# One block for the first write, the gated products and the second write, with products by chunk of four tiles and half of the weights

**Profile.** How to read it: one execution, slowest core, us unless ns; L and a number is a source line. 1 busy time by engine, 2 the same in 40 slices (tenths; PEclk the granted TensorE clock), 3 DMA queues, 4 the chain that set the end, 5 groups by cost and what they waited for, 6 DMA issues and landing times. The chain is left out here.

```text
span 2516.3 us, 37012 instructions
## 1 busy us (share of the span) xinstructions
PE 2202.4 (88%) x11560; PEld 1807.4 (72%) x11560; DVE 1299.9 (52%) x1750; ACT 1048.0 (42%) x1584; POOL 945.7 (38%) x623
## 2 busy tenths in 40 slices
PE   4899959999967998599999399993299999998999
PEld 3777746666646887488888399992288888887887
DVE  4777736777746987411111256764744444444222
ACT  2444426888865876411111256654221222222111
POOL 0111116999966775000000178773422222222111
PEclk8899977999987998799999699996699999999999
DMA  3678742333325663522222558776555555555343
GB/s 132 188 244 255 223 115 74 101 101 100 96 62 194 227 225 150 184 67 68 75 75 58 188 210 309 295 272 210 173 179 174 191 179 176 185 173 175 126 147 100
DMA packets 202446, 407.46 MB, mean 162 GB/s; under 512 B 15411, under 2 KB 130867, under 8 KB 175493
## 3 DMA queue, kind: packets, MB, share of 16 engines
q1 hardware_dynamic: 202372, 406.53, 49.1%
HBM read 271.73 MB, written 134.48 MB: 161 GB/s over the span
## 5 line engine op out<-in xcount | busy, mean ns | idle before, releaser
L2266 PE MATMUL s_psF<-s_f_wh,s_f_xh 128*128 (+1 forms) x1024 | 400.3, 391 | 68.3 <-DVE s_f_wl L2294 68.3
L2267 PE MATMUL s_psF<-s_f_wl,s_f_xh 128*128 (+1 forms) x1024 | 399.8, 390 | 0.0
L2268 PE MATMUL s_psF<-s_f_wh,s_f_xl 128*128 (+1 forms) x1024 | 399.5, 390 | 0.0
L2278 DVE TENSOR_TENSOR s_f_xl<-s_f_xr,s_f_xh 128x2048 fp32r<-128x2048 f32 x64 | 146.7, 2293 | 423.6 <-ACT s_f_xh L2237 423.6
L941 POOL TENSOR_TENSOR s_a_pl<-s_a_pf,s_a_ph 128x1024 fp32r<-128x1024 f32 x128 | 302.1, 2393 | 22.4 <-ACT s_a_pf L906 22.3
L2266 PEld LDWEIGHTS s_psF<-s_f_wh,s_f_xh 128*128 128x128 f32 x1024 | 193.1, 189 | 109.5 <-issue 69.1
L851 DVE TENSOR_REDUCE s_a_mx<-s_psS 128x1 f32<-128x512 f32 (+7 forms) x256 | 185.1, 754 | 120.0 <-PE s_psS L781 119.6
L1850 POOL TENSOR_TENSOR s_w_yl<-s_w_y,s_w_yh 128x1024 fp32r<-128x1024 f32 x32 | 76.0, 2401 | 452.6 <-ACT s_w_yh L1779 452.6
L2220 POOL TENSOR_TENSOR s_f_q<-s_f_q,s_f_sz 128x512 f32<-128x512 f32 x64 | 85.6, 1338 | 425.6 <-DVE s_f_q L2284 425.6
L2245 ACT ACTIVATE s_f_wh<-s_f_q 128x512 f32 (+1 forms) x64 | 40.4, 632 | 445.7 <-PE s_psF L2268 398.4
L2267 PEld LDWEIGHTS s_psF<-s_f_wl,s_f_xh 128*128 128x128 f32 x1024 | 193.2, 189 | 40.1
(11 more groups left out here) (283 smaller groups left out, 5396.4 us busy)
## 6 DMA issues: line engine op xcount, KB each, us to landing
s_f_xr<-xnT SPq DMA_DIRECT2D x64, 1024.0 KB, 6.8
s_q_xt<-xT SPq DMA_DIRECT2D x16, 1024.0 KB, 7.7
s_q_xc<-xP SPq DMA_DIRECT2D x16, 1024.0 KB, 9.7
hsD<-s_q_hs SPq DMA_DIRECT2D x16, 1024.0 KB, 4.9
s_w_hin<-hsD SPq DMA_DIRECT2D x16, 1024.0 KB, 5.0
hs<-s_w_res SPq DMA_DIRECT2D x16, 1024.0 KB, 3.9
mlpT<-s_m_mo SPq DMA_DIRECT2D x16, 1024.0 KB, 5.7
s_w_y<-mlpT SPq DMA_DIRECT2D x16, 1024.0 KB, 6.6
```

The lines of the kernel that those rows point to most:

```text
L2266: pe.matmul(psF[p][:], xh[:, p, kt], rh, start=(kt == 0), stop=False)
L2267: pe.matmul(psF[p][:], xh[:, p, kt], rl, start=False, stop=False)
L2268: mm = pe.matmul(psF[p][:], xl[:, p, kt], rh, start=False, stop=(kt == KD - 1))
L2278: dve.tensor_tensor(xl[:, p], xr[:, p], xh[:, p], ALU.subtract).then_inc(x_lo, 1)
```

**Starting point.**

| what | before |
|---|---|
| median of three runs | 2513.02 us |
| profiled execution | 2518.05 us, span 2516.3 us |
| TensorE (PE) busy | 2202.4 us, 88% |
| VectorE (DVE) busy | 1299.9 us, 52% |
| ScalarE (ACT) busy | 1048.0 us, 42% |
| GpSimd (POOL) busy | 945.7 us, 38% |
| HBM read / written | 271.73 / 134.48 MB |

**Task.**

```python
hidden = rat_write(hidden, attn_out, attn_wod_w, attn_wab_w, attn_wab_b, attn_du_w, attn_du_b)  # first write
mlp_in = rat_read(hidden, mlp_read_w, mlp_read_g, mlp_read_b, 2)       # y = einsum(x, W), normalised over H
g_in, u_in = mlp_in[..., :H], mlp_in[..., H:]
gate = jnp.einsum('bli,oi->blo', g_in, mlp_in_w[0])                    # 512 -> 2048
up = jnp.einsum('bli,oi->blo', u_in, mlp_in_w[1])                      # 512 -> 2048
mlp_out = jax.nn.silu(gate) * up
hidden = rat_write(hidden, mlp_out, mlp_wod_w, mlp_wab_w, mlp_wab_b, mlp_du_w, mlp_du_b)        # second write

def rat_write(res, y, wod_w, wab_w, wab_b, du_w, du_b):
    o_d = y @ wod_w.T                         # 520 outputs
    A_B = y @ wab_w.T + wab_b                 # 112 outputs
    delta = softplus(o_d[..., H:] @ du_w.T + du_b)
    A_neg = -softplus(A_logit)
    A_bar = exp(delta * A_neg)
    B_bar = (A_bar - 1.0) / (A_neg - 1e-5) * B_proj
    return hs * A_full + out * B_full         # A_full, B_full: A_bar and B_bar with the skip column added
```

**Change tried.**

- The first write, the products and the second write become three sets of functions that run in one block; the engines no longer meet between them. Every tile of SBUF in them gets a fixed address in a map of zones (`S` for raw data, `W` for weights, `XB`, `XA` for two chunks of split reads, `E` for the rest), and waits on semaphores guard each place that is used again. The set-up block of the first write stays.
- The products go by half of the weights (eight pieces, all kept split), within it by chunk of four tiles, within it by piece: 64 units as before, written out without a loop. Two chunks of split reads are held in place of all four, so each read is loaded and split once per half, twice in all. Gate and up side have two PSUM banks each in place of four. One unit's result is stored at a time (512 floats a partition, two buffers) in place of four units' at once.
- Inside the tail of the first write: four tiles of reads and two pieces of weights are loaded and split, and unit 0 runs before the last tile's reads are transposed.
- Inside the last eight units: the second write's weights are loaded and split, and its first tile loaded and split.

```diff
-        build_write1(nc, io, k)
-        build_mlp(nc, io, k)
-        build_write2(nc, io, k)
+        build_middle(nc, io, k)
...
+def build_middle(nc, io, k):
...
+    w1 = build_write1(nc, io, k, zone)
+    mlp = build_mlp(nc, io, k, zone, w1)
+    w2 = build_write2(nc, io, k, zone, mlp)
+    with nc.Block() as block:
+        @block.sync
+        def _(sp):
+            w1["sync"](sp, lambda i: mlp["sync_ahead"](sp, i))
+            mlp["sync"](sp, w2["sync_ahead"], w2["load_y"])
+            w2["sync"](sp)
...
 # steps(): the hook after(i) runs behind the i-th step past the last tile
+        if after is not None and s >= tiles:
+            after(s - tiles)
...
 # build_mlp
+        ahead = {UNITS - 8: (0,), UNITS - 7: (1,), UNITS - 6: (2, 3), UNITS - 5: (4,), UNITS - 4: (5,), UNITS - 3: (6, 7)}
...
+        def load_weights(sp, m):
+            if m >= 2:
+                sp.wait_ge(w_lo, m - 1)
+            else:
+                sp.wait_ge(w1["o_mm"], TILES)
+            sp.dma_start(wraw[:, m % 2].rearrange("p t j -> p (t j)"), io["wmlp"][m]).then_inc(w_in[m % 2], 16)
...
+        def scalar_ahead(act, i):
+            if i == 0:
+                hi_x(act, 0)
+                hi_w(act, 0)
+            if i == 1:
+                hi_x(act, 1)
+                hi_w(act, 1)
+            if i == 2:
+                hi_x(act, 2)
+                hi_x(act, 3)
+
+        def gpsimd_ahead(pool, i):
+            if i == 1:
+                lo_x(pool, 0)
+                lo_w(pool, 0)
+                lo_x(pool, 1)
+                lo_w(pool, 1)
+            if i == 2:
+                lo_x(pool, 2)
+                lo_x(pool, 3)
+
+        def unit(pe, u):
+            half, chunk, m = parts(u)
+            xh, xl = xs[chunk % 2]
+            if chunk == 0:
+                pe.wait_ge(w_lo, KS * half + m + 1)
+            if m == 0:
+                pe.wait_ge(x_lo, CH * (u // KS + 1))
+            if u == 0:
+                pe.wait_ge(w1["res_ok"], C * TILES)
+                pe.wait_ge(w1["t_ev"], 4 * TILES)
+            for side, bank, done, freed in ((0, psG, mm_g, sil_ok), (1, psU, mm_u, mo_ok)):
+                if u >= 2:
+                    pe.wait_ge(freed, u - 1)
+                for i in range(KH):
+                    kt = side * KH + i
+                    for a, b in ((w[m][0], xh), (w[m][0], xl), (w[m][1], xh)):
+                        mm = pe.matmul(bank[u % 2][:], a[:, kt], b[:, :, kt], start=(i == 0 and a is w[m][0] and b is xh),
+                                       stop=(i == KH - 1 and a is w[m][1]))
+                mm.then_inc(done, 1)
+
+        def tensor_ahead(pe, i):
+            if i == 2:
+                unit(pe, 0)
+
+        def sync(sp, load_w2, load_y):
+            for m in range(2, 4):
+                load_weights(sp, m)
+            for u in range(UNITS):
+                if u + 4 < KS:
+                    load_weights(sp, u + 4)
+                if u < UNITS - KS and 1 <= u % KS <= CH:
+                    load_reads(sp, CH * (u // KS + 1) + u % KS - 1)
+                if 0 <= u - (CHUNKS - 1) * KS + 1 < KS:
+                    load_weights(sp, KS + u - (CHUNKS - 1) * KS + 1)
+                for i in ahead.get(u + 1, ()):
+                    load_w2(sp, i)
+                if u == UNITS - 3:
+                    load_y(sp)
+                half, chunk, m = parts(u)
+                sp.wait_ge(mo_ok, u + 1)
...
+                sp.dma_start(dst, mo[:, u % 2].rearrange("p (t j) -> p t j", j=P)).then_inc(mo_out[u % 2], 16)
+            for p in range(2):
+                sp.wait_ge(mo_out[p], 16 * UNITS // 2)
...
+            for u in range(UNITS):
+                act.wait_ge(mm_g, u + 1)
+                if u >= 2:
+                    act.wait_ge(mo_ok, u - 1)
+                act.activation(sil[:, u % 2], psG[u % 2][:], ACT.Silu).then_inc(sil_ok, 1)
+                if u + 4 < KS:
+                    hi_w(act, u + 4)
+                if u < UNITS - KS and 1 <= u % KS <= CH:
+                    hi_x(act, CH * (u // KS + 1) + u % KS - 1)
+                if 1 <= u - (CHUNKS - 1) * KS < KS:
+                    hi_w(act, KS + u - 1 - (CHUNKS - 1) * KS)
+                if u == CHUNKS * KS:
+                    hi_w(act, KM - 1)
+                for i in ahead.get(u, ()):
+                    hi_w2(act, i)
+                if u == UNITS - 2:
+                    hi_y(act, 0)
+                    hi_y(act, 1)
```

More of the change, by code:

```diff
@@ L71, in turn, with steps @@
         return self.reg * (per // ring) + (self.off // ring * per + extra)
-def steps(eng, tiles, depth, unroll, body, peel=0):
+def steps(eng, tiles, depth, unroll, body, peel=0, start=0, after=None):
     head = -(-max(depth, peel) // unroll) * unroll
     turns = (tiles - head) // unroll
-    for s in range(head):
+    for s in range(start, head):
         body(Step(None, s, tiles), s % unroll, lambda d, s=s: 0 <= s - d < tiles)
@@ L142, in allocators, with shelf, put, banks @@
     return sb, ps, sem
+def shelf(nc, tag, start, end):
+    at = start
+    def put(name, shape, dt=F32):
+        nonlocal at
+        handle = nc.alloc_sbuf_tensor_at(tag + name, shape, dt, offset=at)
+        at += -(-4 * math.prod(shape[1:]) // 32) * 32
+        assert at <= end, (tag, name, at, end)
+        return handle
+    return put
+def banks(nc, tag, *named):
+    with ExitStack() as c:
+        return [c.enter_context(nc.psum_tensor(tag + name, shape, F32)) for name, shape in named]
 def spread(ap, *dims):
@@ L960, in build_write1 @@
         du = sb("w_du", [S0, H])
+        spf = sb("w_spf", [P, KD * 2 * HD + HD])
+        pick = sb("w_pick", [NH, KH, P])
+        pa = sb("w_pa", [P, 2, 1 + NW])
+        yraw = sb("w_y", [P, KH * P])
+        yh = sb("w_yh", [P, KH, P], F32R)
+        yl = sb("w_yl", [P, KH, P], F32R)
+        sb = shelf(nc, "s3_", zone["S"], zone["S"] + 4 * zone["slot"] // 2)
+        ypart = sb("w_yp", [P, 2, 2, KH * P])
+        rr = sb("w_rr", [NH, B, L])
+        sb = shelf(nc, "s3_", zone["XB"], zone["XA"])
+        hin = sb("w_hin", [P, 2, D])
+        t = sb("w_t", [P, C, H])
+        ab = sb("w_ab", [P, C - 1, H])
+        sb = shelf(nc, "s3_", zone["E"], zone["end"])
+        res = sb("w_res", [P, 2, D])
+        g = sb("w_g", [P, 2, C - 1, H])
+        hT = sb("w_hT", [P, KD, P])
+        yn = sb("w_yn", [P, 2, H])
+        gT = sb("w_gT", [P, 2, 2, KH * P])
+        sp_ = sb("w_sp", [P, H + NA])
+        gate = sb("w_gate", [P, 5, NA])
+        dlT = sb("w_dlT", [S0, P])
+        nst = sb("w_nst", [P, 2, 6])
+        nmv = sb("w_nmv", [P, 2, 2])
+        nsc = sb("w_nsc", [P, 2, 2])
         one_c = sb("w_one", [P, 1])
         eps_c = sb("w_eps", [P, 1])
[L963 to L965 removed]
         gam = sb("w_gam", [P, 2 * KH])
         bet = sb("w_bet", [P, 2 * KH])
[L968 to L972, removed]
+        psA, psB, psD, psX, psT0, psT1, psR = banks(
+            nc, "s3_", ("w_psA", [P, 512]), ("w_psB", [P, 512]), ("w_psD", [P, 512]), ("w_psX", [P, 512]),
+            ("w_psT0", [P, 512]), ("w_psT1", [P, 512]), ("w_psR", [P, 2, 512]))
+        psT = [psT0, psT1]
         psL = psT[1][0:S0, 0:P]
         with ExitStack() as c:
[L977 removed]
+            sb = shelf(nc, "s3_", zone["XA"], zone["E"])
+            _, _, sem = allocators(nc, c, "s3_")
             PT = 2
@@ L1532, in build_write2, with sync, body @@
-def build_write2(nc, io, k):
+        def sync(sp, after):
+            def body(s, p, live):
+                q = 1 - p
+                if live(0):
+                    if (s - 2).exists():
+                        sp.wait_ge(o_ok, count(s - 2, 1, 1))
+                    sp.sem_inc(k["settled"], 1)
+                    b_, kt_ = place(s)
+                    for half in range(2):
+                        src = io["oT"][half].rearrange("(g p) t -> p g t", p=P)
+                        sp.dma_start(ypart[:, p, half].rearrange("p (g j) -> p g j", j=P),
+                                     src[:, ds(b_ * KH, KH), ds(kt_ * P, P)]).then_inc(o_in[p], 16)
+                if live(1):
+                    if (s - 3).exists():
+                        sp.wait_ge(t_ok, count(s - 3, C, C))
+                    sp.sem_inc(k["settled"], 1)
+                    if (s - 3).exists():
+                        sp.wait_ge(res_ok, count(s - 3, C, SKIP))
+                    sp.sem_inc(k["settled"], 1)
+                    sp.dma_start(hin[:, q], io["hsD"][ds((s - 1).at(P), P), :]).then_inc(h_in[q], 16)
+                if live(3):
+                    sp.wait_ge(res_ok, count(s - 3, C, C))
+                    sp.sem_inc(k["settled"], 1)
+                    sp.dma_start(io["hs2"][ds((s - 3).at(P), P), :], res[:, q]).then_inc(st_out[q], 16)
+                if live(5):
+                    sp.wait_ge(g_ev, count(s - 5, 2, 2))
+                    sp.sem_inc(k["settled"], 1)
+                    sp.dma_start(io["giT"][ds((s - 5).at(), 1)].rearrange("o p f -> (o p) f"),
```

(282 more changed lines are left out.)

1356 lines of the change are left out of this document (525 added, 831 removed).

**Effect.** The kernel now needs 2.3% less time.

The changed kernel took 2456.36 us (median of four, 2449.66 to 2459.1) against 2514.07 us for the kernel before: ratio 0.9765, interval 0.9732 to 0.9799, 57.7 us less. The profiled execution took 2459.1 us, its span is 2457.4 us.

What follows compares the result with a forecast made beforehand. The prediction took TensorE to bound the gated products and the change to remove its waits at two seams: 2513 - 19 (first seam) - 40 (second seam) = 2454 us, range 2440 to 2474.

Steps and rivals of the forecast that it cites:

- The products themselves stay as they are.: Gated products: the 1,536 matmuls are kept, 64 units of 5.44 us or 348 us, with second loads and splits hidden under them.
- Second seam, 40 us forecast: Between products and second write: TensorE's 38.8 us wait goes under the last eight units and full clock continues; net 40 us.
- The half clock at its start: Start of the second write: some 6 us at 0.47 us a matmul, worth 3 us, to become full clock.
- The 1 to 2 us allowed for a late second tile: Second write: its second tile, loaded only behind the last product's store, may cost 1 to 2 us.
- First seam, 19 us forecast: Between first write and products: splitting reads and weights inside the tail ends the products near 1371 us, 19 us sooner.
- Unit 0 was forecast at 1010 us: Tail of the first write: unit 0 can start behind the last read product, about 1010 us.
- unit 2 at 1032: Start of the products: weights 2 and 3 load late, behind unit 0, which puts unit 2 at about 1032 us.
- Unit 0 was to run at the slow clock: Tail of the first write: unit 0, starting at about 1010 us, runs at the slow clock.
- from there 62 units of 5.44 us: Products from unit 2 at about 1032 us: 62 units of 5.44 us end near 1371 us.
- The strongest rival in the prediction: Products: each engine's single order with two raw buffers stalls TensorE about 1 us per unit; 2514 us; within 0.5% 0.02, slower 0.02.
- Weights 2 and 3 are loaded only when the last store of the first write has landed.: First seam: these loads wait for the first write's last store, now behind unit 0, putting unit 2 at about 1032 us.

**Why the prediction was right, and where it missed.**

The kernel became faster because TensorE no longer stands still while the next stage loads and splits its operands. This is the main cause, and the runs show it. There are two such places, called seams: the first between the first write and the gated products, the second between the products and the second write. With the second seam alone put back (the second write's weights and first tile loaded behind the last product) the kernel took 2500.32 us, with the first alone put back 2469.81 us, and with both 2508.94 us, 0.9994 of the kernel before (0.9975 to 1.0012), against 2456.36 us for the change. The rest of the change, taken together, gains or costs nothing measurable. A unit below is four tiles by one weight piece: 24 matmuls and one silu, 5.44 us, 64 in all; units 0 to 31 use the first half of the weights and the others the second, and the change of halves is where one follows the other.

- **The products themselves stay as they are.** Right but for one place. TensorE again needs 20 us for 90 matmuls, and the 16 further loads and splits of reads lie under it except at the change of halves, below.
- **Second seam, 40 us forecast.** Right in its mechanism and nearly in size. From the start of the last product to that of the first matmul behind it, 39.16 us became 0.24, and the second write's own stretch fell by 3.0 us: 41.9 us in all. The half clock at its start had been put at 3 us, and its first tile took 14.21 us in place of 17.10. The 1 to 2 us allowed for a late second tile did not come: its first matmul followed without a wait. TensorE waited 0.33 and 1.20 us later, before the third and the fourth tile, where before it had waited 0.74 us before the fourth. The wait itself is the cause and not the meetings of the engines: in one block, with the loads put back, TensorE waited 38.0 us.
- **The clock's part of it.** In the run with that seam put back the granted clock is 0.50 of full speed (1.2 GHz) in the 5 us behind the wait; after the change it is 1.00. The Trainium skill, page "TensorE: Matmul & The Clock Gate", section "What's actually happening", says that the array is clocked at 1.2 GHz when it has been idle and at 2.4 GHz when it is busy. The traces agree here, 0.47 us a matmul behind the wait before the change and 0.30 without one after it.
- **First seam, 19 us forecast.** Mis-sized: 15.7 us counted from the last read product. Unit 0 was forecast at 1010 us and came at 1009.0, unit 2 at 1032 and came at 1030.25. Unit 0 was to run at the slow clock; only eight of its 24 matmuls did (a step of 0.43 us from start to start, the others 0.23), and this cost nothing, as unit 2 was bound by its weights. What failed is the step "from there 62 units of 5.44 us" to an end near 1371 us. The sum is itself loose, as 62 units are 337.3 us and end at 1369.3; and from unit 2's first matmul to the start of the last one it took 342.4. The excess is about 5 us, in two pieces. TensorE had waited 7.54 us, so nine matmuls behind that ran at a step of 0.43 instead of 0.23 us, some 2 us. And it waited 2.97 us before unit 31, the last of the first half of the weights. The forecast put such losses at nothing, though the products before lost 8 us: some 2.4 at half clock at their start, and 4.4 in three waits for split reads (1.35, 1.52 and 1.50 us, before the second to fourth unit). In the changed order those three are gone, and the two pieces above stand in their place.
- **The wait near the change of halves.** The strongest rival in the prediction was that the fixed order of silu and splits on each engine, with two raw buffers, would stall TensorE in every unit. It did so once in 64 units, near the change of halves, where reads and weights are both renewed: behind the silu of unit 28 ScalarE stood 6.97 us before the load of a read tile, the silu of unit 29 came behind that split, and unit 31, which needs the bank that this silu empties, waited for it. The lag had grown over units before. The queue holds each read load behind a weight load that waits for a split two pieces back: the four read loads were issued at 1158.85, 1167.01, 1176.31 and 1185.57 us, up to 9.3 us apart against 5.44 for a unit, and the two PSUM banks hid this until unit 31. This is read from the trace; no run here changed that order. The price was 3 us and not 59. In the five other runs of this order the same wait was 3.00 to 3.88 us, with half clock behind it.
- **"Weights 2 and 3 are loaded only when the last store of the first write has landed."** Only half of it. These are the weights that units 2 and 3 need. With the two loads ahead of the wait for the landing the wait before unit 2 was still 6.7 us, and the kernel took 2455.78 us. With the loads ahead of the issue of that last store, which waits for transposes placed behind unit 0, it was 0.99 us, and the kernel took 2442.42 us; of that gain the trace shows 5.9 us between the last read product and the last gated one.

The total (2454 forecast, 2456.36 measured) came closer than its terms, and that is partly luck: the first seam gave 3 us less than forecast, the second 2 us more, and the traces differ by 1.2 us in the stretch where TensorE's instructions did not change.

**What to carry to other kernels.**

Look in the timeline for the waits of the bounding engine where one stage ends and the next begins. Here such a wait was almost wholly won (38.9 of 39.2 us at the second seam, 15.7 us where TensorE had waited 19.1 at the first), because the next stage's loads and splits found room in memory and idle time on the other engines under the last units, and the second was worth its own length plus the half-clock matmuls behind it. With the loads left where they were, the single block with its new order and map brought nothing here. The start of the first unit is not the gain, the last unit's end is: loading early let unit 0 start 25 us sooner and the last product only 16.6. Check that the second and third unit's operands don't queue behind a store that waits for the early unit itself. And where a queue's order holds both, a load moved past a store's landing but not past its issue gains little. The longest wait of this kind is still there: before the first matmul of the linear layer TensorE waits 61.70 us before the change and 60.88 after it.

```profile
1805.53 0.76 PE L2266 MATMUL s_psF<-s_f_wh,s_f_xh 128*128 128x512 f32 x1 [61.70 <-DVE s_f_wl L2294]
```

**What the runs showed of the hardware that had not been expected.**

- Granted clock and idle time: TensorE's wait of 7.54 us before unit 2 left it at 0.59 of full speed on average over the next 5 us, its wait of 2.97 us before unit 31 left it at 1.00, during the wait and in the 5 us behind it (the changed kernel; columns: stretch, length, PE, PEld, DVE, ACT, POOL busy, PEclk, DMA share, GB/s):

```profile
1030.20:1035.20 5.00, 4.95 (x13) 3.93 (x14) 2.46 (x3) 1.54 (x2) 0.00 (x0) 0.59 0.77 263
1189.90:1193.10 3.20, 0.30 (x2) 0.00 (x0) 1.37 (x2) 2.46 (x4) 0.00 (x0) 1.00 0.02 8
1193.10:1198.10 5.00, 4.92 (x22) 4.08 (x23) 2.72 (x3) 1.46 (x3) 0.00 (x0) 1.00 0.59 158
```

- But the length of a wait alone did not tell what followed. With both seams put back TensorE waited 3.00 us at the same place, and the next 5 us had 0.66:

```profile
1200.90:1205.90 5.00, 4.97 (x15) 3.98 (x16) 2.67 (x3) 1.58 (x3) 0.00 (x0) 0.66 0.61 163
```

  The other four runs waited 3.34 to 3.88 us there and had 0.66 behind it too. And in the changed kernel itself, behind the wait of 2.95 us before unit 0, the clock fell to 0.57 on average from 1010.2 to 1014.2 us, where behind the 2.97 us before unit 31 it did not. The waits of 1.35 to 1.52 us in the products before were followed by no slow matmuls.
- ScalarE's table load between a copy and a silu costs 1.28 us, and the silu starts right behind it (in the run with the two weight loads moved ahead of the store's issue: 1011.08 + 1.28 = 1012.36, silu at 1012.37). The Trainium skill, page "ScalarE: Activation LUTs", section "What ACT_TABLE_LOAD costs", gives about 1283 ns for the load, which agrees, and a further drain of about 1380 ns, which this row does not show; the measurement decides.
- Code that was the same reached the last read product at different times: the changed kernel at 1001.27 us, the one with the second seam put back at 1005.06, and the one with the two weight loads ahead of the last waits at 993.80, though the three do not differ up to there. A single pair of spans can't show a difference of 5 us between kernels; differences between points within a trace can.
